# Eight of sixteen key-spread copies of a chunk issued from ScalarE's DMA queue instead of SyncE's

**Trace summary.** How to read it: one execution, slowest core, us unless ns; L and a number is a source line. 1 busy time by engine, 2 the same in 40 slices (tenths; PEclk the granted TensorE clock), 3 DMA queues, 4 the chain that set the end, 5 groups by cost and what they waited for, 6 DMA issues and landing times. The chain is left out here.

```text
span 640.8 us, 11702 instructions; the slowest of 8 cores (631.9 to 640.8 us)
## 1 busy us (share of the span) xinstructions
PE 578.8 (90%) x4732; PEld 405.2 (63%) x4732; DVE 382.6 (60%) x708; ACT 330.8 (52%) x560; POOL 225.8 (35%) x221
## 2 busy tenths in 40 slices
PE   5899999979898898889989989798999998788997
PEld 3677777727775675667756654365468864555774
DVE  2655455658775666575258874799946623524454
ACT  3376777836865675673545616400023525555755
POOL 1435778543331231130014534122263101641653
PEclk9999999978997898795999999899989999989999
DMA  8910000002211211120000005000000000200000
GB/s 217 293 42 2 1 1 0 1 16 44 52 23 31 49 28 34 40 34 1 1 2 1 2 2 199 1 0 1 0 2 4 3 2 4 84 1 0 1 1 16
DMA packets 23172, 19.77 MB, mean 31 GB/s; under 512 B 18448, under 2 KB 20240, under 8 KB 22224
## 3 DMA queue, kind: packets, MB, share of 16 engines
q1 hardware_dynamic: 23120, 19.04, 11.5%
HBM read 15.11 MB, written 0.26 MB: 24 GB/s over the span
## 5 line engine op out<-in xcount | busy, mean ns | idle before, releaser
L1096 DVE TENSOR_REDUCE s_top<-s_s_ps 128x16 f32<-128x1024 f32 x36 | 44.1, 1224 | 51.0 <-PE s_s_ps L887 44.1
L717 POOL CAST s_Qbd<-s_Q 32x512 fp32r<-32x512 f32 x56 | 34.0, 608 | 98.1 <-ACT s_Q L679 95.1
L887 PE MATMUL s_s_ps<-s_Kbd,s_Qbd 64*128 64x256 f32 x432 | 40.8, 326 | 20.9 <-issue 13.7
L1026 ACT ACTIVATE s_E<-s_E 128x1024 f32<-128x1024 f32 x36 | 38.0, 1054 | 31.9 <-DVE s_E L1098 31.8
L887 PEld LDWEIGHTS s_s_ps<-s_Kbd,s_Qbd 64*128 64x128 f32 x432 | 32.9, 213 | 29.4 <-issue 27.1
L917 PEld LDWEIGHTS s_o_ps<-s_Vbd,s_PT 128*64 128x64 f32 x1152 | 38.8, 145 | 18.0 <-issue 12.4
L1098 DVE TENSOR_TENSOR s_E<-s_s_ps,s_top 128x1024 f32<-128x1024 f32 x36 | 44.1, 1224 | 1.2
L1340 POOL TENSOR_TENSOR s_h<-s_u,s_a 128x512 f32<-128x512 f32 x16 | 20.2, 1280 | 68.4 <-ACT s_u L1309 68.4
L917 PE MATMUL s_o_ps<-s_Vbd,s_PT 128*64 128x18 f32 x1152 | 42.4, 217 | 1.5 <-ACT s_PT L1058 1.5
L1058 ACT COPY s_PT<-s_t_ps 128x512 f32<-128x512 f32 x72 | 38.5, 583 | 9.0 <-PE s_t_ps L903 8.4
L903 PE MATMUL s_t_ps<-ident,s_E 128*128 128x128 f32 x288 | 41.7, 291 | 0.0
(11 more groups left out here) (486 smaller groups left out, 1478.5 us busy)
## 6 DMA issues: line engine op xcount, KB each, us to landing
s_Kbd<-s_K SPq DMA_DIRECT2D x112, 32.0 KB
s_C<-in_ctxT SPq DMA_DIRECT2D x9, 256.0 KB, 3.0
others<-in_xT SPq DMA_DIRECT2D x1, 1792.0 KB, 14.0
s_raw_experts<-in_s_gate SPq DMA_DIRECT2D x1, 1280.0 KB, 6.0
s_raw_experts<-in_s_up SPq DMA_DIRECT2D x1, 1280.0 KB, 8.7
s_raw_experts<-in_s_down SPq DMA_DIRECT2D x1, 1280.0 KB, 5.8
s_w_down<-in_s_down SPq DMA_DIRECT2D x1, 1024.0 KB, 8.5
s_raw_experts<-in_s_gate SPq DMA_DIRECT2D x1, 1024.0 KB, 11.2
```

Of the source, the lines that this page charges most:

```text
L717: pool.tensor_copy(Qbd[rows, part, :, i % 2], Q[rows, part].bitcast(F32)).then_inc(placed, 1)
L887: mm = pe.matmul(s_ps[:, tile, columns], Qbd[u][rows, q, at], Kbd[rows, u, k, at], start=(q == 0), stop=(q == k == 1 and not masked))
L1026: act.activation(E[:, pr % 2], E[:, pr % 2], ACT.Exp, scale=DH ** -0.5).then_inc(exp_ready, 1)
L1096: dve.tensor_reduce(top[:, e], s, AX_X, ALU.max).then_inc(top_ready, 1)
```

**Timings so far.**

- time, median of 3: 639.19 us (638.13 to 639.74)
- profiled execution, its own time: 642.61 us
- its span in the profile: 640.8 us (cores 631.9 to 640.8)
- granted TensorE clock, by core: 0.951 to 0.967
- PE busy: 578.8 us (90%)
- DVE busy: 382.6 us (60%)
- ACT busy: 330.8 us (52%)
- POOL busy: 225.8 us (35%)
- key-spread copies, issued on SyncE's queue: 112 of 32.0 KB

**Computes.**

```python
qh = _split_heads(q @ wq + bq, B)
kh = _split_heads(k @ wk + bk, B)
vh = _split_heads(v @ wv + bv, B)
logits = jnp.einsum('bhqd,bhkd->bhqk', qh, kh) / jnp.sqrt(jnp.float32(DEPTH))
weights = jax.nn.softmax(logits, axis=-1)
attn = jnp.einsum('bhqk,bhkd->bhqd', weights, vh)
concat = attn.transpose(0, 2, 1, 3).reshape(B, S, D_MODEL)
return concat @ wo + bo
```

**Patch.** A helper `spread(queue, n, u, heads)` takes the engine and the heads. SyncE issues all 16 heads for chunk 1 as before and the even eight for chunks 2 to 7. ScalarE issues the odd eight for chunks 2 to 7, in pair 3 of chunk n, after its copies of the transposes and before the square for the norm, the copy of the queries and the next exponential. The semaphores and their counts are the same.

```diff
--- before.py
+++ after.py
@@ -818,25 +818,25 @@
 
             return n * 8 + (8 if u else 16)
 
+        def spread(queue, n, u, heads):
+            queue.wait_ge(k_copied, n + 1)
+            for h in heads:
+                rows = slice(h * DH, (h + 1) * DH)
+                queue.dma_start(Kbd[rows, u, :, :, h % (H // 4), :].bitcast(F32), K[rows, u].bitcast(F32)).then_inc(k_spread[u], 16)
+
         @block.sync
         def _(sp):
-            def spread(n, u):
-                sp.wait_ge(k_copied, n + 1)
-                for h in range(H):
-                    rows = slice(h * DH, (h + 1) * DH)
-                    sp.dma_start(Kbd[rows, u, :, :, h % (H // 4), :].bitcast(F32), K[rows, u].bitcast(F32)).then_inc(k_spread[u], 16)
-
             if router:
                 router.load(sp, router_w)
             if chunk_count > 1:
                 sp.wait_ge(spread_zeroed, 1)
-                spread(1, 1)
+                spread(sp, 1, 1, range(H))
 
             def reload(n, u):
 
                 sp.wait_ge(v_ready[1], n + 1)
                 sp.dma_start(C[:, u], w["ctxT"][:, bass.ds(n * W + 2 * W, W)]).then_inc(c_loaded[u], 16)
-                spread(n + 2, u)
+                spread(sp, n + 2, u, range(0, H, 2))
 
             for n in range(chunk_count - 2):
                 reload(n, n % 2)
@@ -1041,6 +1041,8 @@
                     if n:
                         act.wait_ge(k_spread[u], (loads(n, u) - (0 if u else 16)) * H)
                     keys.copy_k(act, z1[:], n + 2, u)
+                if pr == 3 and inside(n, 2):
+                    spread(act, n + 2, u, range(1, H, 2))
                 if pr == 3 and norm.has(n - 1):
                     norm.square(act, n - 1)
                     if n == LAST:
```

**Effect.** Run time went up by 1.8%.

The change makes the kernel slower: 651.34 us (median of 4, 647.63 to 652.45) against 639.34 us, a ratio of 1.0181 with a 95% interval of 1.0136 to 1.0226. The profiled execution took 652.45 us, its slowest core spans 650.7 us.

The account below looks back on a forecast made before the run. The spread of a chunk's keys was taken to bound the chunk. Undisturbed issues gave 636 us, slowed matmuls 652, full queue exclusion 669, partial near 655; partly shared with slowed matmuls was chosen: 658 us, range 633 to 678.

Parts of the forecast that it names:

- The spread bounds a chunk before the change: SyncE's 16 copies take 11.46 us; TensorE idles 2.17 us, then scores take 1.65 us instead of 0.98; chunk 22.8 us.
- The delay along ScalarE: Eight issues in ScalarE's in-order stream take 5.7 us; TensorE's weighing and the chunk's later pairs move by 4.1 us.
- The clock: If the new 4 us stall slows TensorE likewise, matmuls behind it take up to 2.7 us more a chunk: 652 us.
- the exclusion of the two queues: Issues on SyncE and ScalarE shut each other out: fully, 669 us; for part of an issue, near 655 us.
- the partly shared case with the slowed matmuls: Queues excluding each other for part of an issue, plus slowed TensorE matmuls; taken as likeliest, 658 us.
- Full exclusion: 16 issues on both queues still need 11.46 us, ScalarE stands about 11 us: +5 us a chunk, 669 us.
- The sum without any exclusion: Both queues issue undisturbed: -0.5 us a chunk, 636 us; with up to 2.7 us a chunk of slowed matmuls, 652 us.

**Why the prediction was right, and which of its steps failed.**

The change gives eight of the sixteen copies that spread a chunk's keys to ScalarE's DMA queue, and took the kernel from 639.3 to 651.3 us (ratio 1.0181, 1.0136 to 1.0226). The forecast was 658 us, range 633 to 678, with a chance of 0.64 for slower. The range is wide and holds "no change" too, so the agreement is judged below step by step.

**Main cause.** ScalarE issues its eight DMAs inside its in-order stream and stands for 6.2 us, ahead of the norm's square, the copy of the queries, an exponential and the copy of the transposes that TensorE waits for. With eight DMAs taken away from ScalarE and nine useless copies of 5.8 us together put in their place, the kernel took 647.8 us; with all sixteen DMAs on SyncE and the same useless copies it took 648.0 us; with eight DMAs on SyncE, the other eight left out and nothing on ScalarE, 610.1 us (the kernel before took some 638 us beside these). So the standing alone makes a loss of 1.6%, whatever the spread does, and the earlier landing, worth 28 us by itself, is worth nothing behind it. The 3.3 us that are left to 651.3 fit the longer hold of the real issues (38.2 us in six chunks, against 34.9 of the useless copies), but no run separates that from a cost of the second queue.

**The spread bounds a chunk before the change: right.** SyncE needed 11.46 us for sixteen issues, TensorE idled 2.2 us on their landing. With eight of them left out, a chunk took 17.6 us that had taken 21.8 us in the mean of all cores (19.7 to 23.6). The forecast read one chunk of 22.8 us, longer than most.

**The delay along ScalarE: right, and close in size.** Counted from the start of the spread, the forecast had the copy of the queries at 6.4 us, the copy of the transposes at about 8.2 and the weighing at about 9.4. The trace has 6.8, 8.3 and 9.4. The forecast said that the scores would lose their wait and still come no earlier: they lost it, and start 18.2 to 18.4 us behind the start of the spread, where the forecast comes to 15.7, and with its 2.7 us of slowed matmuls to 18.4.

**The clock: right as a term.** The forecast let the matmuls slowed behind the old stall run at full speed and then, as a condition, slowed those behind the new one, for up to 2.7 us a chunk, 652 us in all. The granted clock falls to 0.50 behind TensorE's new idle time of 2.7 us and 1.25 us, as it did behind the old one of 2.2 us. Filling the idle time of the changed kernel with useless matmuls took it to 636.8 us, 12.5 to 14.5 us less, and its granted clock to 0.99. Filling that of the kernel before saved 14.1 us (to 624.3 us, from 638.4 us beside it). Within these errors the clock costs both alike, and at a clock that stays up the change is slower by 12.5 us, as much as without the filling. By the same figures about half of the 28 us that a shorter spread brings by itself is the clock (an estimate, 638.4 less 624.3 us).

**Failed: the exclusion of the two queues.** "I take the partly shared case with the slowed matmuls as the likeliest, 658 us." Two queues that issue at once were to shut one another out for part of each issue, and this was to cost 6 us. They hardly did: eight issues on SyncE took 5.77 us and the eight on ScalarE beside them 6.22 us, a median of 678 and 714 ns each, against 677 ns in the kernel before. Full exclusion would have needed 11.46 us for the sixteen. The sum without any exclusion, 652 us, is next to the 651.3 measured; the 6 us on top of it were this step. That 652 comes so near is in part luck. It adds 2.2 us to each of six chunks, and the trace has 2.8 us more in each of five (mean of all cores), and on core 4 a gain of 3.0 us behind the last spread.

The Trainium skill, in Perfetto Trace Analysis, section DMA Instruction — HWDGE (DVE, Sync), says that the block that generates descriptors is locked for exclusive use by one sequencer while it does so. If an issue were such a lock from end to end, the kernel would have come to about 669 us by the forecast's own sum. Sixteen issues in 6.22 us are 0.39 us each, so by this estimate about half of an issue (0.72 us from one to the next) at most can exclude the other queue. The Trainium skill, in DMA: Bandwidth & Descriptors, section Issuing engines are not separate DMA queues, says that issuing from several engines at once saves only the sequencer's time. The trace agrees, with 11.46 us on SyncE alone and 6.22 us on both, and in the kernel before this time was what bounded a chunk.

**Missed altogether: the middle.** The forecast weighed only eight issues against none. With four heads on ScalarE, a hold of 3.1 us, the one execution that counts took 621.3 us, some 17 us under the kernel before: the spread lands early enough not to be waited for, TensorE idles 0.9 us, and the clock stays up. In the one chunk whose four issues held ScalarE for 4.3 us, TensorE idled 0.8 and 1.25 us, the clock fell, and the chunk took 22.7 us instead of 18.5. The size of the gain rests on one execution and is not settled; its direction is, as every core spans less (610.4 to 619.5 us) than any core of the kernel before (631.9 to 640.8).

**Still open.** Filling TensorE's idle time also gives it work that has to end before the next real matmul, so the 14 us are the clock's cost less what the filling itself delays. What the second queue itself costs is not measured; no more than the 3.3 us named above is left for it, and that is within the noise. Placing the eight issues at other points of ScalarE's stream was not tried.

**What to carry to other kernels.**

A DMA issued from an engine that computes is an instruction of that engine: with 128 rows of 256 bytes it takes 0.7 us of the stream, and several in a row are one hold. Read from the timeline how much the loop has in hand at that place, and move only as many issues as fit. Here four issues, a hold of 3.1 us, paid; eight, a hold of 6.2 us, cost more than the earlier landing won; and one hold of 4.3 us already lost. And when a wait is traded for another, compare at the same clock: a stall's second cost, the slowed matmuls behind it, moves with the stall.

**What the runs showed of the hardware.**

- Two queues issue side by side: 8 copies in 5.77 us on SyncE and 8 in 6.22 us on ScalarE at once, against 5.72 us for 8 and 11.46 us for 16 on SyncE alone. Single issues are longer, up to 1.98 us on ScalarE, and on SyncE up to 1.29 us in the change and 1.54 us in the kernel before.
- An idle time of TensorE of 2 to 2.7 us was followed by some 3.5 to 7 us at the 1.2 GHz level (granted clock 0.50) in the chunks read of both kernels. In the kernel with four heads on ScalarE one of 0.88 us was not, and the matmuls ran at full speed throughout the chunk; in another chunk of it, idle times of 0.82 and 1.25 us, with 1.2 us of matmuls between them, were followed by a granted clock of 0.50.
